# Moving one key product ahead of the scores and splitting the first attention's row maxima

**Profiler page.** How to read it: one execution, slowest core, us unless ns; L and a number is a source line. 1 busy time by engine, 2 the same in 40 slices (tenths; PEclk the granted TensorE clock), 3 DMA queues, 4 the chain that set the end, 5 groups by cost and what they waited for, 6 DMA issues and landing times.

```text
span 1042.2 us, 20641 instructions
## 1 busy us (share of the span) xinstructions
PE 990.1 (95%) x8447; PEld 712.2 (68%) x8455; DVE 509.3 (49%) x1230; ACT 436.9 (42%) x651; POOL 297.2 (29%) x470
## 2 busy tenths in 40 slices
PE   7998969999999999999999999999999999999997
PEld 5565646544467777758656656776766778999996
DVE  6687799966268788513143056873123234000000
ACT  5767568765455555441232245552122122112121
POOL 4034111111045555441231014675011011423211
PEclk9999989999999999999999999999999999999998
DMA  8600000000050100000000020007103146755500
GB/s 264 101 2 2 1 1 1 1 1 1 1 122 3 43 3 3 2 0 1 1 1 1 0 101 3 3 2 227 36 21 121 41 164 232 248 189 187 176 20 1
DMA packets 55358, 60.54 MB, mean 58 GB/s; under 512 B 23603, under 2 KB 47071, under 8 KB 55266
## 3 DMA queue, kind: packets, MB, share of 16 engines
q1 hardware_dynamic: 52322, 52.93, 16.3%
q0 software_dynamic: 2944, 6.30, 1.9%
HBM read 54.76 MB, written 7.21 MB: 59 GB/s over the span
## 4 chain that ended last, share of the span: by engine, by line
PE 79%; DVE 12%; ACT 3%; issue 2%; POOL 1%; DMA 1%; DVEq 0%; POOLq 0%; ACTq 0%
PE ps L2034 16%; PE ps L2355 11%; PE ps L2499 8%; PE ps L2512 8%; PE ps L1871 6%; PE ps L1911 5%; PE ps L1946 4%; PE ps L2433 3%; DVE max_rows L935 2%; PE ps L2168 2%; DVE small L1005 2%; PE ps L1868 2%; PE ps L1953 2%; PE ps L1809 2%; PE ps L1919 2%
## 5 line engine op out<-in xcount | busy, mean ns | idle before, releaser
L935 DVE TENSOR_REDUCE max_rows<-ps 128x2 f32<-128x512 f32 (+2 forms) x176 | 149.7, 904 | 79.9 <-PE ps L1871 52.3
L2034 PE MATMUL ps<-r_w,r_k 128*128 128x256 f32 x512 | 113.2, 381 | 2.5 <-ACT r_k L1707 2.5
L2355 PE MATMUL ps<-r_a,r_w 128*128 128x512 f32 x256 | 112.0, 593 | 3.1 <-ACT r_a L1522 3.1
L2034 PEld LDWEIGHTS ps<-r_w,r_k 128*128 128x128 f32 x512 | 96.4, 190 | 18.6 <-issue 4.4
L1442 ACT ACTIVATE r_a<-ps 120x1024 f32<-120x1024 f32 (+1 forms) x80 | 77.5, 1022 | 65.2 <-PE ps L1919 65.0
L2355 PEld LDWEIGHTS ps<-r_a,r_w 128*128 128x128 f32 x256 | 48.2, 190 | 59.8 <-issue 56.0
L2499 PE MATMUL ps<-r_a,w_block 128*128 128x128 f32 x736 | 86.4, 275 | 1.0 <-ACT r_a L1771 1.0
L2499 PEld LDWEIGHTS ps<-r_a,w_block 128*128 128x128 f32 x736 | 85.6, 192 | 2.5 <-ACT r_a L1771 1.0
L1707 ACT ACTIVATE r_k<-ps,pvec 128x512 f32<-128x512 f32 x64 | 44.0, 687 | 101.0 <-PE ps L2355 101.0
L2512 PE MATMUL ps<-w_all,r_a 128*128 x368 | 83.2, 379 | 0.2 <-issue 0.2
L1779 ACT ACTIVATE r_a<-ps 128x512 f32<-128x512 f32 x46 | 27.5, 597 | 129.6 <-PE ps L2499 129.6
(11 more groups left out here) (275 smaller groups left out, 1765.2 us busy)
## 6 DMA issues: line engine op xcount, KB each, us to landing
w_block<-in_L_ffn_W SPq DMA_DIRECT2D x23, 1024.0 KB, 6.0
w_all<-in_L_ffn_W SPq DMA_DIRECT2D x8, 1024.0 KB, 9.6
r_w<-in_L_xattn_a_li_w SPq DMA_DIRECT2D x4, 1024.0 KB, 6.2
x_rows<-x_all SPq DMA_DIRECT2D x4, 512.0 KB, 3.0
x_rows<-r_a SPq DMA_DIRECT2D x4, 512.0 KB, 2.9
x_all<-in_x SPq DMA_DIRECT2D x3, 512.0 KB, 5.4
y_all<-in_L_ffn_w_gate SPq DMA_DIRECT2D x1, 1024.0 KB, 8.8
y_all<-in_L_ffn_w_up SPq DMA_DIRECT2D x1, 1024.0 KB, 11.3
```

Source lines behind the costliest of these rows:

```text
L935: ins_ = dve.tensor_reduce(rows[:, j:j + count, :, 0], src, AX.X, ALU.max, negate=True)
L2034: ins_ = pe.matmul(o[:, t // 2, (t % 2) * D:(t % 2 + 1) * D], src[:, c, t * P:(t + 1) * P], w[:, c, :], start=(c == 0), stop=(c == chunks ...
L2355: ins_ = pe.matmul(o, LI[a]["li2"][:, c, m * P:(m + 1) * P], FT3[:, c, :], start=(c == 0), stop=(c == KC - 1))
```

**Starting point.**

| what | value |
| --- | --- |
| median of three runs | 1042.64 us (1042.3 to 1043.19) |
| the profiled execution's own time | 1043.9 us |
| its span in the trace | 1042.2 us |
| TensorE busy | 990.1 us, 95% of the span |
| VectorE busy | 509.3 us, 49% |
| ScalarE busy | 436.9 us, 42% |
| chain of work that ended last | PE 79%, DVE 12%, ACT 3% |
| line of VectorE's maxima (L935) | 149.7 us busy, 79.9 us idle before it, 52.3 of them until the scores of L1871 |

**Reference program.**

```python
# L0: x (8, 256, 256), context (8, 120, 128); 16 heads of 16
scores = jnp.einsum('bhqd,bhkd->bhqk', qh, kh) * scale
attn = jax.nn.softmax(scores, axis=-1)
out = jnp.einsum('bhqk,bhkd->bhqd', attn, vh)
...
# a1 (causal=True, keys from x) and a2 (causal=False, keys from the context); 16 heads of 32
a = jax.nn.softmax(jnp.einsum('bhsd,bhtd->bhst', q, k) * D ** (-0.5), axis=-1)
if causal:
    s, t = (a.shape[-2], a.shape[-1])
    mask = (jnp.arange(t)[None, :] > jnp.arange(s)[:, None]).astype(a.dtype)
    a = a * mask
o = jnp.einsum('bhst,bhtd->bhsd', a, v)
```

**Modification.** In a1 and a2, from each attention's second unit on, as long as there are scores to run ahead, the first key product of strip 2 is issued ahead of those scores; the transposed maxima of those two attentions go to bank 7 (strip 3's key bank). In L0 the maxima are taken as in the other attentions: strip 3 alone, strip 2 alone, then strips 0 and 1 together; strip 3 is the first in the second half of the scores, and the products with the values wait for the maximum of strip 2.

```diff
-        def max_bank():
+        def max_bank(n):
-            return key_bank(2).bitcast(BF16)
+            return key_bank(2 if UNIT_OF[n][0] == "L0" else 3).bitcast(BF16)
...
-                    for j, count in ((2, 2), (0, 2)) if UNIT_OF[n][0] == "L0" else ((3, 1), (2, 1), (0, 2)):
+                    for j, count in ((3, 1), (2, 1), (0, 2)):
                         dve.wait_ge(sem["s_done"], 4 * n + (1 if j == 3 else 4))
...
-                        if j == (2 if UNIT_OF[n][0] == "L0" else 3):
+                        if j == 3:
                             ins_.then_inc(sem["half_max"], 1)
...
-                def scores(n):
+                def scores(n, keys_of=None):
                     a = UNIT_OF[n][0]
+                    if keys_of is not None:
+                        key_scores(keys_of, (2,), 0)
...
-                    scores_of(n, (0, 1), 0)
+                    scores_of(n, (3, 0, 1), 0)
                     if n >= FIRST[a] + 3:
-                        scores_of(n, (3,), 0)
                         pe.wait_ge(sem["sums_read"], n - 2)
-                        scores_of(n, (2,), 0)
-                    else:
-                        scores_of(n, (2, 3), 0)
-                    scores_of(n, (0, 1, 3, 2), 1)
+                    scores_of(n, (2,), 0)
+                    scores_of(n, (3, 0, 1, 2), 1)
...
-                def keys_and_shifts(n):
+                def keys_and_shifts(n, begun=False):
...
                     pe.wait_ge(sem["maxT_ready"], n + 1)
-                    key_scores(n, (2, 3), 0)
+                    key_scores(n, (3,) if begun else (2, 3), 0)
                     key_scores(n, (2, 3, 0, 1), 1)
...
                     if n + 2 < FIRST[a] + COUNT[a]:
-                        pe.wait_ge(sem["half_max"], n + 3)
+                        pe.wait_ge(sem["value_max" if a == "L0" else "half_max"], n + 3)
...
-                        if n + 2 < n1 and not begun and not third:
-                            scores(n + 2)
+                        ahead = n + 2 < n1 and not begun and not third
+                        keys_ahead = ahead and a != "L0"
+                        if ahead:
+                            scores(n + 2, n + 1 if keys_ahead else None)
...
-                            keys_and_shifts(n + 1)
+                            keys_and_shifts(n + 1, keys_ahead)
```

More of the change, by code:

```diff
@@ L1433, in max_copy @@
                     act.wait_ge(sem["maxT_done"], n + 1)
-                    act.activation(maxT[:], max_bank()[:, 0:S], ACT.Copy).then_inc(sem["maxT_ready"], 1)
+                    act.activation(maxT[:], max_bank(n)[:, 0:S], ACT.Copy).then_inc(sem["maxT_ready"], 1)
                 def exponentials(n):
@@ L1903, in max_transposes @@
                         at = 2 * MAX_PARTS * t
-                        ins_ = pe.transpose(max_bank()[:, t * P:(t + 1) * P], MX_HIGH[:, at:at + P], identb[:])
+                        ins_ = pe.transpose(max_bank(n)[:, t * P:(t + 1) * P], MX_HIGH[:, at:at + P], identb[:])
                     ins_.then_inc(sem["maxT_done"], 1)
@@ L1985, in sums_and_values @@
                     if n + 2 < FIRST[a] + COUNT[a]:
-                        pe.wait_ge(sem["value_max"], n - L0_UNITS + 3)
+                        pe.wait_ge(sem["value_max"], n + 3)
                     if a == "a1":
```

**Predicted.** The prediction took TensorE to bound a1 and a2, with VectorE next, and VectorE's maxima to end last in L0. Gains of 6.4 (a1), 2 (a2) and 1.6 us (L0) sum to 10 us: 1032.5 us, range 1026 to 1039 us.

**Effect.** New time over old: 0.9854, so faster.

The changed kernel takes 1027.85 us (median; 1026.38 to 1028.45) against 1042.91 us for the kernel before beside it: a ratio of 0.9854, with a 95% interval of 0.9837 to 0.9871. That is 15.1 us less. The profiled execution took 1028.45 us, its span is 1026.7 us (1042.2 before).

The account below looks back on a forecast made before the run.

Parts of the forecast that it names:

- The cause: a1, a2: strip 2 starts late, waiting for ScalarE's copy; its key product put first removes a stall of 0.2 to 0.3 us.
- The term of a1: a1: the removed stall of TensorE's weight loads gives 0.22 us for each of 29 units, 6.4 us.
- The limit behind it: a1: VectorE's maxima come next; of about 0.5 us before the transposes only some 0.3 us is slack.
- The term of a2: a2: same order, shorter score products, stall less plain; 0.15 us for each of 13 units, 2 us.
- the number: L0: starting with strip 3 lets VectorE begin about 0.3 us earlier; 0.2 us for eight units, 1.6 us.
- one step wrong: L0: about half of the 16 units have ScalarE full with other work, so only eight were counted as gaining.

**Why the prediction was right, and too small.**

**The cause was named rightly.** The prediction said that strip 2, one of TensorE's four strips, starts late in a1 and a2 (the second and third attention), because its scores wait until ScalarE has copied the values out of their bank, and that a key product of strip 2 put first lets the strip work during that wait. So it is. The change took 15.1 us off (1027.85 against 1042.91 us), and by the traces 12.8 us of it lie in a1 and a2. With the same key product issued behind the scores the kernel took 1039.66 us; with strip 3's product put into the very stall, and VectorE given time to spare (one reduction of a unit over half of the keys), 1041.23 us, while strip 2's product ahead with the same spare time gave 1024.14 us. In a1 the stretch of a unit from the transposes of the maxima to the sums fell from 2.89 to 2.48 us with strip 2's product, and stayed at 2.89 us with strip 3's, although the weight loads no longer waited for ScalarE's copy there.

"Tiles operate independently", says the Trainium skill, TensorEngine Tiling (Array Packing), Key Properties. The trace agrees: before the change six weight loads of three strips, 0.18 us each, lie within 0.31 us in a1.

**The term of a1 was a quarter short, by a wrong measure.** The prediction took the stall of the weight loads, 0.23 us, for what the product would take away and so for the gain: 0.22 us for each of 29 units, 6.4 us. By the starts of the transposes it is 8.47 us, 0.28 us for a usual unit. The stall in the loads is not the measure. With strip 2's product ahead and VectorE given time to spare, the loads still wait for ScalarE's copy (29 times, 6.0 us in all from 285 to 410 us), and the unit is 0.43 us shorter; with strip 3's product in the stall that wait is gone, and the unit is no shorter. What counted was how much of the late strip's queue moved ahead of the wait, and that was one product: 0.41 us of TensorE's part of the turn.

**The limit behind it was named rightly.** The prediction said that VectorE's maxima come next in a1 and that some 0.3 us of slack is all there is. Of the 0.41 us, 0.13 us went into a wait for VectorE and 0.28 us were left. With VectorE's last reduction of a unit cut to half the keys, a1 went from 4.27 to 4.11 us a unit and the kernel to 1024.14 us; the same cut without the key product ahead left it at 1041.06 us.

The Trainium skill, TensorEngine Tiling (Array Packing), PSUM Bottleneck, warns that tiling speeds up TensorE but not the emptying of PSUM, which may become the bottleneck. The trace agrees: after the change VectorE's reading of the score banks is on the chain of a1 with 2.42 us of each turn of 4.27 us.

**The term of a2 is the step that failed most in size.** The prediction found the stall there "less plain" and took 0.15 us for 13 units, 2 us. It is 0.33 us a unit, 4.33 us, more than in a1, because VectorE has slack there and takes nothing back: the chain of a2 is TensorE's alone. The stall was in the trace of before, but inside a merged row of 29 loads with one start and one busy time. Two narrow windows show it (counted loads: durations, first to last start), the one from 659.25 to 659.40 us and the one from 659.35 to 659.50 us:

```profile
L1868 PEld LDWEIGHTS ps<-r_v,r_q x3: 187/187/187, 659.1 to 659.1; 32*128 32x128 f32 x3
```

```profile
L1868 PEld LDWEIGHTS ps<-r_v,r_q x4: 181/181/181, 659.4 to 659.5; 32*128 32x128 f32 x4
```

No load starts between 659.1 and 659.4 us, and ScalarE's copy of the values (658.77 us, 0.60 us long) ends at 659.37 us: the same wait as in a1. As there, its length is not the gain.

**L0 came out near the number, with one step wrong.** The prediction took 0.2 us for eight of the 16 units of L0 (the first attention), 1.6 us, as VectorE would begin about 0.3 us earlier and the other units have ScalarE full. In the unit looked at, VectorE's wait for the scores did fall by 0.39 us (0.57 to 0.18 us), for 0.07 us more of reductions (2.22 to 2.29 us). But units with other work for ScalarE gained too: of eight such turns six came down by 0.19 to 0.27 us and one by 0.06 us, and only the one with most of it grew longer (5.75 to 5.97 us). ScalarE's exponentials and its other work now lead the chain there. With L0 alone as before the kernel took 1029.52 us, 1.67 us more than with the whole change; the traces of L0 differ by 2.46 us between the kernels before and after.

**What to carry to other kernels.**

Where products run in independent strips of TensorE, count each strip's work behind its last wait. In this kernel the strip with the most of it ended the turn, and only its own product, moved ahead of the wait, brought time (0.41 us of TensorE's part of a turn); another strip's product, put into the gap, brought none. The length of the gap said little: it stayed where the turn got shorter, and went where the turn stayed. Before counting on the whole gain, look for the engine that comes next (VectorE, 0.13 us of 0.41 us in a1), and open a merged row of the timeline with narrow windows before taking a stall for small.

**What the runs showed of the hardware.**

TensorE's clock did not fall at the same places in nearly equal programs. The granted clock from 80 to 86 us, in L0, in the kernel after and then in the kernel with strip 2's key product behind the scores, whose L0 is the same program (us, busy of each engine, granted clock, DMA share, GB/s):

```profile
80.00:86.00 6.00, 3.79 (x47) 2.80 (x50) 3.17 (x7) 4.31 (x5) 4.63 (x3) 0.81 0.00 0
```

```profile
80.00:86.00 6.00, 3.58 (x66) 2.64 (x62) 3.78 (x8) 4.54 (x5) 4.81 (x3) 1.00 0.00 0
```

In the first the records have TensorE at half its clock (1.2 instead of 2.4 GHz) for a stretch that follows an idle time: its transposes at 83.27 us came after 2.21 us of waiting for ScalarE. The second has the same idle time (2.22 us, up to its transposes at 82.73 us) and as much work ahead of it (TensorE busy for 5.78 and 5.77 us from 74 to 80 us), and stays at full clock. One unit of L0 takes 5.30 us with the lower clock and 3.89 us without, and L0 63.45 and 62.08 us.

Both programs of L0 meet it in some traces and not in others. Of the six traces with the changed L0, four have such a stretch (L0 takes 63.4 to 63.5 us) and two have none (62.08 us). Of the two with L0 as before, the kernel before has one (0.88 from 80 to 86 us, 65.91 us) and the kernel with L0 alone put back has none (1.00, 64.85 us). Like against like, L0's change is worth 2.46 us with the stretch and 2.77 us without; the 1.67 us between the times of whole kernels can mix both. It fits in size that the kernel with the key product behind the scores, whose trace has no such stretch, came out 1.3 us lower than expected. That is not shown: each trace is one execution, and how often each kernel meets the stretch was not measured.
